# Weighted rows of a pair of slots: one product and two additions in place of four operations with a factor

## The chip, the cores and the metric

The kernel runs on one core of a Trainium2 chip. A core has five engines with instruction streams of their own: TensorE (PE, its weight loads PEld), VectorE (DVE), ScalarE (ACT), GpSimd (POOL) and SyncE (SP). DVEq is the sequencer of VectorE, which reads VectorE's instructions in order, works out addresses and waits for semaphores. The metric is the device time of one execution in microseconds (us).

## What is computed

Four graph layers over 4096 nodes with 128 features, each with a layer norm, a ReLU and a residual. The change lies in the last layer, an attention with two heads of 64 features:

```python
conv = jnp.einsum('nd,hdf->hnf', x, kernels)
a_self = jnp.einsum('hnf,hf->hn', conv, att_kernels[:, :F])
a_neigh = jnp.einsum('hnf,hf->hn', conv, att_kernels[:, F:])
scores = jax.nn.elu(a_self[:, :, None] + a_neigh[:, None, :], alpha=1.0)
mask = jnp.exp(adj * NEG_BIG) * NEG_BIG
p = jax.nn.softmax(scores + mask[None, :, :], axis=-1)
out = jnp.einsum('hnm,hmf->hnf', p, conv)
return out.transpose(1, 0, 2).reshape(N, H * F)
```

For each node and head this is a weighted mean of its neighbours' rows of `conv`; numerator and denominator are summed together, the denominator as a 65th column of ones.

## The kernel before

The nodes are sorted by their number of neighbours. The 12 x 128 nodes with the most are handled densely, as three blocks of 512 columns against all 32 tiles of rows: 96 steps (`STEPS`), written out one by one for each engine. The other 20 tiles of 128 nodes (`FAR`) have short lists; for them two neighbours' rows at a time, a pair of slots, are gathered and added with their weights. One such pair for one tile is a turn; there are 80 (`TURNS`), and `beside(g)` places them beside the dense steps 12 to 71, one or two to a step.

A dense step g: TensorE multiplies the scores of a tile (`rank3`, L988), ScalarE takes an exponential (`grow`, L755), VectorE bends it (`score`, L1525, 1024 elements), ScalarE takes the second exponential (`weights`, L759), VectorE masks it with the adjacency (`masked3`, L1531, 1024 elements), TensorE sums (`weigh3`, L1001). A ring of five buffers lets TensorE and ScalarE run ahead of VectorE by up to some steps.

A turn s: GpSimd gathers two rows of 132 float32 for each of 128 nodes into `landed` (L607, one indirect DMA per slot, four pairs of slots in turn): 2 x 65 columns of the two heads, and two score terms. VectorE loads the turn's tile number i into a register (`value_load`, L1552) and adds the score terms (`reach_out`, L1554, 4 elements); ScalarE, VectorE, ScalarE make the four weights `gain4` of them (L771, `bend` at L1562, L775); VectorE adds the two weighted rows to the tile's sum `sum3` (`gain`, L1566 to L1576): for each of two slots and two heads one operation, a 65-column piece times its weight, plus the sum. The sum of tile i is addressed through the register.

VectorE's program of a step, in order: `reach_out` of the step's turns, `score` of the next step, `bend`, `masked3`, `gain` of the step's turns. `gain` waits for the weights (semaphore `press4`) and, through `gained`, for the turn before; between its two slots it waits for the first slot's operations. `gained` is raised once per slot. GpSimd waits for `gained` before it gathers into the slots that turn s-4 used (L620). After steps 39 and 71 VectorE finishes a dense block (`finish`, L1547); after step 72 it divides the sums (`late_turns`, L1587) and `leave_row` (L1597) writes out the 20 tiles beside the last steps. There are no more than 80 turns here, so the loop in `late_turns` is not entered.

Of the kernel before, what the change touches and what calls it, by code (L numbers as in the profile page):

```python
# [5 lines left out]
P = 128  # L6
F = 128
N = 4096
T = N // P
HEADS = 2  # L10
FH = F // HEADS
# [30 lines left out]
ALU = mybir.AluOpType  # L42
# [53 lines left out]
def build(nc, x, adj_t, w0, b0, beta, w2t, b2, k3, att, out):  # L96
    with ExitStack() as ctx:
# [5 lines left out]
        def sem(name):  # L103
            if name not in sems:
                sems[name] = ctx.enter_context(nc.semaphore(name))
            return sems[name]
# [19 lines left out]
        def view(at, nbytes, dt):  # L126
            v = arena[:, at // 4:(at + nbytes) // 4]
            return v if dt == F32 else v.bitcast(dt)
# [79 lines left out]
        sum3 = view(16384, (FAR + 1) * (F + 2) * 4, F32).rearrange("p (i c) -> p i c", c=F + 2)  # L208
        landed = view(27308, LAND * ROW3 * 4, F32).rearrange("p (s c) -> p s c", c=ROW3)
# [37 lines left out]
        gain4 = small[:, 64:80].rearrange("p (r c) -> p r c", r=4)  # L247
# [56 lines left out]
        def tile(a, i):  # L304
            return a[:, bass.ds(i, 1), :].rearrange("p o f -> p (o f)")

        def col(a, i):
            return a[:, bass.ds(i, 1)]
# [731 lines left out]
        def _(dve):  # L1040
            c = Tally(sem("dve_chain"))
# [11 lines left out]
            for t in range(T):  # L1053
                ins = nc.vector.tensor_scalar(key_diag[:, t, :], ident[:], key_col, float(2 ** t), ALU.mult, ALU.mult)
# [84 lines left out]
            for g, (g0, i0, i1) in enumerate(GROUPS):  # L1139
                cells = member[:, spot[g]:spot[g + 1]].rearrange("p (k i) -> p k i", k=CLASSES)  # L1140
                ins = nc.vector.tensor_tensor(
                    cells, order[:, i0:i1].unsqueeze(1).to_broadcast([P, CLASSES, i1 - i0]),
                    grid[:, 0:CLASSES].unsqueeze(2).to_broadcast([P, CLASSES, i1 - i0]), ALU.is_equal)
# [164 lines left out]
            with dve.Fori(0, J // 2) as g2:  # L1308
                for u in range(2):
# [4 lines left out]
                    for k in range(4):  # L1314
                        i = g2 * 8 + u * 4 + k
                        ins = nc.vector.scalar_tensor_tensor(tile(xr, i), tile(pooled, i), col(none, i),
                                                             tile(xr, i), ALU.add, ALU.add)
# [117 lines left out]
            with looped(dve, T // 2, (c, 6)) as b:  # L1435
                for u in range(2):
                    i = b * 2 + u
# [126 lines left out]

            def gain(s, r, first, i):
                dve.wait_ge(sem("press4"), s + 1)  # L1566
                dve.wait_ge(sem("gained"), s * 2 + 1)
                for k in range(2):
                    if k:
                        dve.wait_ge(sem("gained"), s * 2 + 2)  # L1570
                    for h in range(HEADS):
                        to = sum3[:, bass.ds(i, 1), h * (FH + 1):(h + 1) * (FH + 1)].rearrange("p o c -> p (o c)")
                        ins = nc.vector.scalar_tensor_tensor(  # L1573
                            to, landed[:, first + k, h * (FH + 1):(h + 1) * (FH + 1)],
                            gain4[:, r, k * HEADS + h:k * HEADS + h + 1], to, ALU.mult, ALU.add)
                    ins.then_inc(sem("gained"), 1)  # L1576

            def late_turns():

                turns = dve.value_load(control[0:1, 1, 4:5], min_val=1, max_val=FAR * KEEP // 2)  # L1580
                with dve.If(turns > TURNS):
                    with dve.Fori(TURNS, turns) as s:
                        i = reach_out(s, 0, 0, "late", s - (TURNS - 1))
                        bend(s, 0)
                        gain(s, 0, 0, i)
                c.wait(dve)
                c.up(nc.vector.reciprocal(per_row, sum3[:, 0:FAR, :].rearrange("p i (h c) -> p i h c", h=HEADS)[:, :, :, FH]))  # L1587
                c.wait(dve)
                nc.vector.memset(zero_col, 0.0).then_inc(sem("sum3"), 1)
# [14 lines left out]
            for g in range(STEPS):  # L1604
                if g == FIRST_STEP:
                    dve.wait_ge(sem("own3"), 16 * FAR)
                for s in beside(g):
                    first = 2 * s % LAND
                    tiles[s] = reach_out(s, s % 4, first, f"landed{first // 2}", 2 * s // LAND + 1)
                if g + 1 < STEPS:  # L1610
                    score(g + 1, (g + 1) % 2, (g + 1) % RING)
                for s in beside(g):
                    bend(s, s % 4)
                masked3(g, g % RING, adj8[:, g % T:g % T + 1, g // T * NB:(g // T + 1) * NB])
                for s in beside(g):
                    gain(s, s % 4, 2 * s % LAND, tiles[s])
                if g % T == 7 and g > T:
                    dve.wait_ge(sem("x_block"), g // T * 16)
                    finish(g // T - 1, (g // T - 1) % 2)
                if g == TURN_STEPS:  # L1620
                    late_turns()
                if TURN_STEPS < g <= TURN_STEPS + FAR:
                    leave_row(g - TURN_STEPS - 1)
# [39 lines left out]
```

## Time and profile before

| | us |
|---|---|
| median of 3 runs | 2254.11 (2253.97 to 2254.55) |
| the profiled execution | 2253.56 |
| its span, first to last instruction | 2251.9 |
| last layer's loop, its steps with turns | 1909 to 2178 of the span |

Over the span PE is busy 71%, DVE 71%, ACT 31%, POOL 39%; the chain of work that ended last is 42% PE and 20% DVE over all layers. How to read the rows further down: times are us from the span's start unless marked ns; "xN" is a count; `out<-in` names the tiles; "idle before" is the engine's idle time just before the instruction, "<-" what ended it; "issue" is time in which the engine waited for nothing that the profile shows. L1573 is line 1573 of the kernel.

### The profile page before, as it was taken

How to read it: one execution, taken by the hardware profiler on the slowest of the kernel's cores; microseconds unless marked ns; L12 is line 12 of the kernel's file. 1: busy time of each engine (PE TensorE's matmuls, PEld its weight loads, DVE VectorE, ACT ScalarE, POOL GpSimd, SP SyncE). 2: the span in 40 equal slices, each digit the busy share in tenths (PEclk: the TensorE clock that was granted, in tenths of full speed). 3: DMA queues.
4: the chain of work that ended last, by engine and by line, in shares of the span. 5: the costliest groups of instructions: out<-in, count | busy, mean ns of one | idle time of the engine just before them, and what ended most of it. 6: DMA issues, size and time to landing. Idle time of an engine off the chain costs nothing.

```text
span 2251.9 us, 36119 instructions
## 1 busy us (share of the span) xinstructions
PE 1600.0 (71%) x10085; PEld 1098.0 (49%) x10085; DVE 1594.7 (71%) x3640; ACT 695.7 (31%) x1055; POOL 871.7 (39%) x995
## 2 busy tenths in 40 slices
PE   4999930366666660039999999985998785666667
PEld 3666620355555550027777777864555781111111
DVE  5899951799989993177777777777223626888898
ACT  4666300000000000015444444433000205666666
POOL 0000023566666667403444444530000106555545
PEclk9999965555555555559999999996999697788889
DMA  4999520311111111400000000000000202222211
GB/s 118 316 325 326 190 43 9 73 42 43 42 42 42 43 43 50 71 0 1 1 0 0 0 0 0 1 3 1 1 1 1 83 4 16 40 41 51 40 41 43
DMA packets 112282, 123.11 MB, mean 55 GB/s; under 512 B 22162, under 2 KB 100146, under 8 KB 111928
## 3 DMA queue, kind: packets, MB, share of 16 engines
q1 hardware_dynamic: 91774, 82.98, 12.5%
q0 software_dynamic: 20416, 38.94, 8.1%
q8 instruction: 53, 0.87, 0.2%
q14 instruction: 39, 0.32, 0.0%
HBM read 110.55 MB, written 11.31 MB: 54 GB/s over the span
## 4 chain that ended last, share of the span: by engine, by line
PE 42%; DVE 20%; issue 20%; DVEq 8%; DMA 4%; POOL 4%; ACT 1%; SPq 1%; POOLq 0%; ACTq 0%
PE ps L917 10%; PE ps L923 9%; PE ps L826 8%; PE ps L498 8%; DVE arena L1573 3%; DVEq L1275 3%; PE ps L976 3%; PE ps L841 2%; DVE arena L1531 2%; DVE arena L1525 2%; DVE ps L1267 1%; DVE arena L1278 1%; POOL sorted_lists L536 1%; DMA arena<-v_table,index_now 1%; POOL small L616 1%
## 5 line engine op out<-in xcount | busy, mean ns | idle before, releaser
L881 PE MATMUL ps<-ident_bf,arena 128*128 128x128 bf16 x2272 | 268.1, 313 | 203.9 <-DVE small L1267 169.9
L558 POOL DMA_INDIRECT arena<-v_table,index_now x320 | 304.1, 950 | 160.0 <-DVE arena L1278 93.3
L584 POOL TENSOR_SCALAR arena<-arena,small 128x512 f32<-128x512 f32 x256 | 232.9, 910 | 331.3 <-PE ps L923 244.6
L881 PEld LDWEIGHTS ps<-ident_bf,arena 128*128 128x128 bf16 x2272 | 230.9, 146 | 241.3 <-DVE small L1267 206.7
L923 PEld LDWEIGHTS ps<-arena 128*128 128x128 f32 x2048 | 268.0, 192 | 97.7 <-issue 58.8
L917 PE MATMUL ps<-arena 128*128 (+1 forms) x512 | 289.9, 649 | 2.7 <-DVE arena L1348 2.7
L725 ACT ACTIVATE arena<-arena,small 128x512 f32<-128x512 f32 x256 | 206.9, 813 | 272.7 <-DVE arena L1359 272.7
L923 PE MATMUL ps<-arena 128*128 128x129 f32 x2048 | 270.5, 275 | 2.5 <-DVE arena L1364 2.5
L1001 PE MATMUL ps<-arena 128*65 128x512 f32 x384 | 225.9, 720 | 47.5 <-DVE arena L1531 47.3
L1359 DVE TENSOR_TENSOR arena<-arena,ps 128x512 f32<-128x512 f32 x256 | 174.5, 685 | 94.7 <-POOL arena L584 63.8
L607 POOL DMA_INDIRECT arena<-head_rows,arena x160 | 152.8, 955 | 196.7 <-DVE arena L1573 84.7
L826 PE MATMUL ps<-arena,adj 128*128 128x385 bf16 x1024 | 212.6, 331 | 9.8 <-DVEq L1058 9.8
L1364 DVE TENSOR_TENSOR arena<-arena,adj 128x512 f32<-128x512 f32 x256 | 181.3, 708 | 32.2 <-ACT arena L725 32.2
L1099 DVE MAX8 arena<-ps 128x8 f32<-128x512 f32 x256 | 177.0, 692 | 10.4 <-PE ps L841 7.4
L1267 DVE CUSTOM_DVE_ANT_0 ps<-arena,ps,small 128x2048 f32<-128x2048 f32 x71 | 167.2, 2355 | 16.9 <-issue 14.7
L498 PE MATMUL ps<-arena,adj 128*128 128x384 bf16 x1024 | 170.0, 328 | 6.8 <-DVEq L1434 6.8
L1267 DVE CUSTOM_DVE_ANT_0 ps<-arena,ps 128x2048 f32<-128x2048 f32 x71 | 163.0, 2296 | 15.7 <-issue 14.0
L667 ACT ACTIVATE adj<-arena 128x1024 f32 x120 | 126.8, 1057 | 75.1 <-DMA arena<-adj_t 75.1
L1278 DVE TENSOR_TENSOR arena<-arena 128x128 f32 x320 | 93.0, 291 | 70.7 <-DMA arena<-v_table,index_now 59.9
L498 PEld LDWEIGHTS ps<-arena,adj 128*128 128x128 fp8e4 x1024 | 100.0, 98 | 76.6 <-issue 9.6
L917 PEld LDWEIGHTS ps<-arena 128*128 128x128 f32 x512 | 133.4, 307 | 5.2 <-issue 5.0
L1525 DVE SCALAR_TENSOR_TENSOR arena<-arena,ps 128x1024 f32<-128x1024 f32 x96 | 116.4, 1214 | 13.7 <-ACT arena L755 13.4
(245 smaller groups left out, 1950.6 us busy)
## 6 DMA issues: line engine op xcount, KB each, us to landing
arena<-adj_t SPq DMA_DIRECT2D x128, 512.0 KB, 5.4
arena<-v_table,index_now POOLq DMA_INDIRECT x320, 2.6
arena<-head_rows,arena POOLq DMA_INDIRECT x160, 2.6
head_rows<-arena SPq DMA_DIRECT2D x1, 2112.0 KB, 6.7
v_table<-arena POOLq DMA_DIRECT2D x32, 64.0 KB, 4.6
arena<-v_table SPq DMA_DIRECT2D x1, 2048.0 KB, 8.8
x_rows<-arena SPq DMA_DIRECT2D x1, 2048.0 KB, 14.0
arena<-x_in SPq DMA_DIRECT2D x1, 1792.0 KB, 11.2
```

Of the source, the lines that this page charges most:

```text
L498: ins = nc.tensor.matmul(ps[:, u, 0:width], adj8[:, t, i * P:(i + 1) * P], src[:, t, 0:width], start=(t == 0), stop=(t == T - 1))
L558: pool.indirect_dma_start(gathered[:, s % SLOTS, :], None, table, bass.IndirectOffsetOnAxis(index_now[:, s:s + 1].bitcast(U32), 0)).then_i ...
L584: nc.gpsimd.tensor_scalar(work[:, t % 4, :], inv_bc[:, j * NB:(j + 1) * NB], neg_eps_inv[:, t:t + 1], 1.0, ALU.mult, ALU.add).then_inc(sem ...
L725: nc.scalar.activation(work[:, u, :], work[:, u, :], ACT.Exp, bias=nbeta, scale=beta_col).then_inc(sem("exp1"), 1)
L826: ins = nc.tensor.matmul(ps[:, i % 2, 0:3 * F + 1], adj8[:, t, i * P:(i + 1) * P], gs[:, t, 0:3 * F + 1], start=(t == 0), stop=(t == T - 1))
L881: ins = nc.tensor.matmul(ps[:, 4 * half + t // 4, (t % 4) * P:(t % 4 + 1) * P], column[:, tt:tt + 1].to_broadcast([P, P]), ident_bf[:], st ...
L917: nc.tensor.matmul(ps[:, u, :], spread(ht, t), blk(ht, j), start=True, stop=True).then_inc(sem("dot1"), 1)
L923: ins = nc.tensor.matmul(sums1(b, s)[:, 0:F + 1], work[:, u, s * P:(s + 1) * P], tile(hp, t)[:, 0:F + 1], start=(first and s % 2 == 0), st ...
L1001: ins = nc.tensor.matmul(ps[0:FH + 1, 4 + b * 2 + h, :], cp[:, t, h, :], work3[w][:, h, :], start=(t == 0), stop=(t == T - 1))
L1099: nc.vector.max(slots[:, u, k * 8:(k + 1) * 8], ps[:, 4 + k % 4, :]).then_inc(sem("ranked"), 1)
L1267: nc.vector.tensor_tensor_reduce(shown, vt[:, half * HB:(half + 1) * HB], shown, 1.0, rowmax if half else 0.0, ALU.mult, ALU.max, row_top[ ...
L1364: nc.vector.tensor_tensor(w, w, adj_u8[:, bass.ds(tt * 4 + u, 1), bass.ds(j * NB, NB)].rearrange("p o n -> p (o n)"), ALU.mult).then_inc(s ...
```

## The change

In `gain` the four operations "piece times weight plus sum" go. One product multiplies the rows of both slots, both heads, in place in `landed` with the four weights, each repeated over 65 columns; it raises a new semaphore `weighted4`. Then two additions, one per slot, add 130 columns each to the tile's sum. The wait for the turn before (`gained`) moves from the front of the group to the first addition, which also waits for the product; the second addition waits for the first. `gained` is raised twice per turn as before.

```diff
             def gain(s, r, first, i):
                 dve.wait_ge(sem("press4"), s + 1)
-                dve.wait_ge(sem("gained"), s * 2 + 1)
+                rows = landed[:, first:first + 2, 0:F + 2].rearrange("p k (h c) -> p k h c", h=HEADS)
+                by = gain4[:, r, :].rearrange("p (k h o) -> p k h o", k=2, o=1).to_broadcast([P, 2, HEADS, FH + 1])
+                nc.vector.tensor_tensor(rows, rows, by, ALU.mult).then_inc(sem("weighted4"), 1)
+                to = sum3[:, bass.ds(i, 1), :].rearrange("p o c -> p (o c)")
+                dve.wait_ge(sem("weighted4"), s + 1)
                 for k in range(2):
-                    if k:
-                        dve.wait_ge(sem("gained"), s * 2 + 2)
-                    for h in range(HEADS):
-                        to = sum3[:, bass.ds(i, 1), h * (FH + 1):(h + 1) * (FH + 1)].rearrange("p o c -> p (o c)")
-                        ins = nc.vector.scalar_tensor_tensor(
-                            to, landed[:, first + k, h * (FH + 1):(h + 1) * (FH + 1)],
-                            gain4[:, r, k * HEADS + h:k * HEADS + h + 1], to, ALU.mult, ALU.add)
-                    ins.then_inc(sem("gained"), 1)
+                    dve.wait_ge(sem("gained"), s * 2 + 1 + k)
+                    nc.vector.tensor_tensor(to, to, landed[:, first + k, 0:F + 2], ALU.add).then_inc(sem("gained"), 1)
```

## Rows read from the trace of the kernel before

**Rows 1.** Busy us of each engine in two stretches; columns: stretch, length, engines.

```profile
1909.00:2178.00 269.00, 179.99 (x374) 41.64 (x375) 232.11 (x613) 166.36 (x283) 145.11 (x152) 0.81 0.20 41
2178.00:2252.00 74.00, 54.79 (x149) 14.02 (x147) 65.18 (x107) 48.85 (x46) 42.14 (x40) 0.98 0.16 47
```

**Rows 2.** The chain that ended last, by line, 1905 to 2180 us.

```profile
by line: issue 34.3%; DVE arena L1573 26.6%; DVE arena L1531 9.2%; DVE arena L1525 9.1%; DVEq L1552 5.4%; DVE small L1554 5.3%; DVE small L1562 4.4%; DVEq L1573 1.8%; DVEq L1554 1.7%; DVE arena L1547 1.0%; DMA small<-self_terms,control 0.8%
```

**Rows 3.** Groups by line, DVE, 1909 to 2178: count, busy us, mean ns, idle before.

```profile
L1573 DVE SCALAR_TENSOR_TENSOR arena<-arena,small 128x65 f32 x320 | 77.1, 282 | 7.4 <-DVE arena L1573 4.6
L1531 DVE SCALAR_TENSOR_TENSOR arena<-arena,adj 128x1024 f32<-128x1024 f32 x60 | 72.9, 1215 | 0.0
...
L1554 DVE TENSOR_TENSOR small<-arena,small 128x4 f32<-128x4 f32 x80 | 14.6, 182 | 36.2 <-issue 28.2 <-DMA small<-self_terms,control 8.0
```

**Rows 4.** Timeline of DVE, two one-turn steps: start us, us, instruction, [idle before].

```profile
1957.27 1.21 DVE L1531 SCALAR_TENSOR_TENSOR arena<-arena,adj 128x1024 f32<-128x1024 f32 x1
1958.41 0.99 DVE L1573 SCALAR_TENSOR_TENSOR arena<-arena,small 128x65 f32 x4
1959.66 0.20 DVE L1554 TENSOR_TENSOR small<-arena,small 128x4 f32<-128x4 f32 x1 [0.27 <-issue]
...
1962.16 0.27 DVE L1573 SCALAR_TENSOR_TENSOR arena<-arena,small 128x65 f32 x1
```

**Rows 5.** Timeline in narrow windows: first three of the four at 1958.41.

```profile
1958.41 0.27 DVE L1573 SCALAR_TENSOR_TENSOR arena<-arena,small 128x65 f32 x1
...
1958.60 0.27 DVE L1573 SCALAR_TENSOR_TENSOR arena<-arena,small 128x65 f32 x1
...
1958.91 0.29 DVE L1573 SCALAR_TENSOR_TENSOR arena<-arena,small 128x65 f32 x1
```

**Rows 6.** Line 1552 on DVE's sequencer: ns min/median/max, first and last start.

```profile
L1552 DVEq TENSOR_LOAD <-turn_tile x80: 299/302/317, 1909.1 to 2173.6; - x80
L1552 DVEq FUSED_REGOPS  x80: 190/190/218, 1909.5 to 2174.0; - x80
```

**Rows 7.** Timeline of DVE, a step with two turns.

```profile
1963.43 0.19 DVE L1554 TENSOR_TENSOR small<-arena,small 128x4 f32<-128x4 f32 x1 [0.28 <-issue]
1964.20 0.16 DVE L1554 TENSOR_TENSOR small<-arena,small 128x4 f32<-128x4 f32 x1 [0.58 <-issue]
...
1966.69 1.00 DVE L1573 SCALAR_TENSOR_TENSOR arena<-arena,small 128x65 f32 x4
1967.91 1.01 DVE L1573 SCALAR_TENSOR_TENSOR arena<-arena,small 128x65 f32 x4 [0.23 <-DVE arena L1573]
1969.20 0.20 DVE L1554 TENSOR_TENSOR small<-arena,small 128x4 f32<-128x4 f32 x1 [0.27 <-issue]
```

**Rows 8.** Chain of waits between that step's two groups: start us, us, what.

```profile
1967.70 0.03 issue
1967.72 0.02 DVEq L1567
1967.74 0.05 issue
1967.79 0.07 DVEq L1573
1967.87 0.05 issue
```

**Rows 9.** Groups by line and shape: float32 operations on two tensors.

```profile
L1176 DVE TENSOR_TENSOR arena<-arena,ps 128x360 f32<-128x360 f32 x1 | 0.5, 530 | 0.1
L1176 DVE TENSOR_TENSOR arena<-arena,ps 128x216 f32<-128x216 f32 x1 | 0.4, 380 | 0.1
...
L1509 DVE TENSOR_TENSOR arena<-arena 128x128 f32<-128x128 f32 x1 | 0.3, 294 | 0.0
```

**Rows 10.** Layer 2: timeline of DVE, and line 1442 on its sequencer.

```profile
1598.26 0.56 DVE L1440 TENSOR_REDUCE arena<-ps 128x128 f32<-128x384 f32 x1 [3.30 <-PE ps L498]
1598.96 0.35 DVE L1443 SCALAR_TENSOR_TENSOR arena<-arena,small,b2s 128x128 f32<-128x128 f32 x1
...
L1442 DVEq ALU_OP  x1: 40/40/40, 1598.3 to 1598.3; - x1
```

**Rows 11.** Group of GpSimd's gathers, 1909 to 2178; and their time to landing.

```profile
L607 POOL DMA_INDIRECT arena<-head_rows,arena x152 | 145.1, 955 | 114.2 <-DVE arena L1573 84.7 <-issue 29.6
...
DMA to landing us min/median/max: 2.5/2.6/10.5
```

## The prediction

> **What bounds the kernel now.** The change touches one function, which runs only inside the last layer's loop, so the first thing to read is that loop's stretch alone. The steps that carry turns (a turn is one pair of gathered slots) lie between 1909 and 2178 us of a span of 2251.9 us. There VectorE is busy 232 of 269 us, TensorE 180, ScalarE 166 and GpSimd 145 [rows 1]: VectorE is the fullest engine, but 37 us of it are idle, so what that idle time is decides. The chain of waits answers it: in this stretch the chain that ends last consists of VectorE's own instructions, of VectorE's sequencer (DVEq) and of "issue", in which nothing that the profile shows is waited for; TensorE and ScalarE have no share worth a line [rows 2]. The groups of instructions say where the idle time stands: 28.2 us lie before L1554, the first operation of a turn, with releaser "issue", and 4.6 us, 20 times, before L1573, the four weighted additions that the change replaces [rows 3]. So two things set the time of this stretch: what VectorE executes, and how soon its sequencer brings the next turn's first operation. Whatever the change adds to either between the start of one turn's L1573 and the next operation goes into the time in full.
>
> **A turn's end before, step by step.** One turn in a step: the big operation L1531 starts at 1957.27, L1573 at 1958.41, and the next turn's L1554 at 1959.66 after 0.27 us of idle "issue" time [rows 4], thus 1.25 us from the first weighted addition to the next turn. In the following step it is 1962.16 to 1963.43, 1.27 us [rows 4, 7]. I take 1.26. Within it, the second of the four starts 0.19 us after the first though the first lasts 0.27: neighbours without a wait overlap. The third starts 0.31 us after the second, since it waits until the second has ended (1958.87) and then needs some 0.03 us more [rows 5]. From the third's start to L1554 are 0.75 us. This is not VectorE's work but its sequencer's: L1552 loads the turn's tile number into a register (0.30 us), works out an address (0.19), and more register work follows [rows 6]. A step with two turns shows that chain by itself: its two L1554, which have only the load of the second number between them, start 0.77 us apart (1963.43 and 1964.20) with 0.58 us idle [rows 7]. So the next turn begins 0.75 us after the last operation for whose release the sequencer had to wait. Today this is the third of four, and the fourth runs in the shadow of the load.
>
> In a step with two turns, the first group starts at 1966.69, the second at 1967.91, the next turn at 1969.20 [rows 7]: 1.22 and 1.29 us. The 0.23 us between the groups are a wait for the group before (0.03 us to pass it), its own instruction, and a register operation of 0.07 with 0.05 us behind it until the addition starts [rows 8].
>
> **The change part by part.** Removed per turn: four operations of 65 elements with a factor from memory, 0.28 us each [rows 3]. Added: one product of 260 elements and two additions of 130.
>
> *Durations.* Products and sums of two float32 tensors stand in the trace at 128 elements (0.294 us), 216 (0.380) and 360 (0.530) [rows 9]: 1.04 ns per element between the last two. So 260 elements cost 0.38 + 44 x 1.04 ns = 0.43 us, 130 cost 0.30. The product's operands have more dimensions and a repeated factor, which no row of this size shows; from below, 0.38 (the 216-element row), from above 0.53 (the 360-element row). I take 0.43.
>
> *Order.* The product no longer waits for the turn before, only for its factors, and needs no register, as it works in place in the landed rows; it can start where the first weighted addition did. The first addition waits for the product, and its target lies at the loaded tile number, so a register operation stands ahead of it. Between today's two groups the register operation comes behind the wait of L1567, under the line of the operation that uses the address, L1573, and not under L1572, which describes the target [rows 8]; I therefore expect it behind the product's end: 0.03 us for the wait, then 0.07 + 0.05. Another place shows the same: L1440 ends at 1598.82, and L1443, which waits for it and uses a register, starts at 1598.96, 0.14 us later [rows 10]. Bounds: 0.03 (address ready early) and 0.23 (a wait of its own ahead of it as well, as between two groups [rows 7, 8]). I take 0.15. The second addition waits for the first: 0.03, and needs no new register, as the third and fourth of today don't.
>
> *Sum for a turn alone in its step.* 0.43 + 0.15 + 0.30 + 0.03 = 0.91 us from the product's start to the second addition's. Only then does the sequencer get to the next load: + 0.75 = 1.66 us against 1.26, that is 0.40 us more. VectorE would stand idle some 0.45 us of it instead of 0.27.
>
> *Two turns in a step.* The second product waits for nothing that is late, so it starts behind the second addition, at 0.91 + 0.21 (the pitch of small neighbours, 0.19 by [rows 5], a little more for 130 elements) = 1.12 instead of 1.22: 0.10 gained. The second group then takes 1.66 instead of 1.29: 0.37 lost. Net 0.27 us.
>
> *All of it.* 60 steps of L1531 hold 80 turns, 20 of them two [rows 3], so 40 hold one. In two steps (one of each sort) the end of a block follows and not a turn; there only the additions' later start counts, some 0.2 and 0.1 us. 39 x 0.40 + 19 x 0.27 + 0.3 = 15.6 + 5.1 + 0.3 = 21.0 us more. The profiled execution took 2253.56 us (span 2251.9 and 1.7 outside it), so 2274.6; the median of the runs shown is 0.55 us higher, so 2275.1 us.
>
> The Trainium skill ("VectorE: DVE Perf Modes", section "The DRAIN you can't avoid") advises to cut the number of operations and not the semaphores, as a semaphore after each operation cost nothing extra in its measurement. This speaks for the change; the rows disagree here, 0.31 us from start to start with the wait against 0.19 without [rows 5]. What the time would be by it is the third rival.
>
> *What is costed at nothing.* GpSimd's gathers wait for the count that the second addition raises; that count comes some 0.2 us later within a turn. GpSimd idles 84.7 us waiting for it, and a pair of gathers (two issues of 0.95 us and 2.6 us until it lands, about 5 us) has the two to three steps until its turn comes, over 7 us [rows 11, 4]. Were that cover gone, up to 0.2 x 80 = 16 us more. ScalarE's two small operations follow VectorE and are ready early; nothing of theirs moves. TensorE has 89 of the 269 us free [rows 1]. Its granted clock averaged 0.81 there, between 1.2 and 2.4 GHz, and 0.98 behind it, where steps are shorter; if it entered that last stretch at the low level, a few us could be lost there. I add 4 us to the upper bound for it. No DMA instruction is moved.
>
> **Rivals.**
> First, *the address is ready early*: the register operation runs during the product. Then the first addition starts 0.12 us sooner: 39 x 0.28 + 19 x (0.27 - 0.24) + 0.2 = 11.7 us, 2266 us. For it: where a turn is alone in its step, L1573 starts without idle time, so its address is worked out during L1531 [rows 4]. Against it: the weights that it waits for are ready by then, and the product will not be. Chance 0.10.
>
> Second, the other side, *the sequencer reads on while an operation waits*: the load of the next tile number, which after the change stands right behind a waiting addition (today another addition stands between), would run under the product and the first addition. If the wait also sits on the addition rather than on its register operation, only VectorE's work is left: 0.43 + 0.03 + 0.30 + 0.03 + 0.21 = 1.00 us per turn, 0.26 less than today for 39 turns and 0.22 + 0.29 less for 19 pairs: 20 us faster, 2234 us. If the register operation still waits for the product, the load starts behind it at 0.6 us, the next turn at 1.37: 39 x 0.11 - 19 x 0.02 = 4 us more, 2258 us, no change that can be told. The point that decides is whether a sequencer instruction right behind a waiting operation starts before that operation does. The row against it: L1440 waited 3.30 us for TensorE, and L1442, the register instruction directly behind it, started with it at 1598.3 and not during the wait [rows 10]. Chances 0.05 and 0.04. The Trainium skill ("Perfetto Trace Analysis", section "DVE / Act Engine Instruction (TENSOR_ADD, Activation, etc)") has the sequencer free to fetch the next instruction as soon as an operation is pushed into a wait queue; that is this rival, and the row of L1442 disagrees.
>
> Third, *waits on the own engine cost nothing, only operations count*: then the three start 0.34 and 0.21 us apart, the next load behind them: 0.55 + 0.75 = 1.30 against 1.26 for a single turn, and for a pair of turns 0.76 + 1.30 against 1.22 + 1.29: 39 x 0.04 - 19 x 0.45 = 7 us less, 2247 us. Against it the pitches of [rows 5]. Chance 0.02.
>
> Fourth, *the product with its repeated factor runs at half the rate*: 260 x 1.04 ns more, 0.27 us x 80 = 22 us on top, 2297 us. No row shows such a rate for float32. Chance 0.03.
>
> **How the numbers follow.** The forecast, 2275 us, has 0.74, with 2281 at its upper end if a separate wait instruction stands ahead of the register operation as well (0.23 in place of 0.15: 0.08 x 80 = 6 us); 0.02 are left for the late clock. The range goes from 2264, under the first rival, to 2284: the forecast's upper end and most of the clock's 4 us. What a measurement of this kernel can tell from no change is about 0.2%, 4.5 us. Slower by more: forecast, first and fourth rival and the clock, 0.89; within: 0.04; faster: 0.07.
>
> **What would show it.** If the steps are right, the profile of the changed kernel has: a product of about 0.43 us and two additions of about 0.30 per turn; 0.15 us between the product's end and the first addition; about 0.91 us from the product's start to the second addition's and 1.66 to the next L1554; idle time before L1554 of about 0.45 us per turn with releaser "issue" (some 38 us in all, against 28.2); no more idle time between two groups of a step; and the stretch from 1909 on longer by 21 us, all else alike. The prediction is wrong if L1552's load starts before the second addition does, if the register operation lies under the product, or if the stretches outside 1909 to 2178 change.

## The result and the profile after

The changed kernel takes 2272.18 us (2272.01 to 2272.63), the kernel before 2254.04 beside it: a ratio of 1.0081, 95% interval 1.0063 to 1.0098, 18.1 us slower. The forecast was 2275, 21 slower. The span of the profiled execution went from 2251.9 to 2270.5 us.

VectorE's groups from 1909 us to the end of the turns, which answer to [rows 3] (line, shape, count | busy us, mean ns | idle before, with what ended it); in the changed kernel L1569 is the product, L1574 are the two additions:

```profile
L1574 DVE TENSOR_TENSOR arena<-arena 128x130 f32 x160 | 47.3, 296 | 15.5 <-DVE arena L1569 12.7
L1569 DVE TENSOR_TENSOR arena<-arena,small 128x260 f32<-128x260 f32 x80 | 34.4, 430 | 0.0
L1554 DVE TENSOR_TENSOR small<-arena,small 128x4 f32<-128x4 f32 x80 | 13.0, 163 | 46.1 <-issue 39.3 <-DMA small<-self_terms,control 6.8
L1562 DVE SCALAR_TENSOR_TENSOR small<-small 128x4 f32<-128x4 f32 x80 | 10.8, 155 | 0.0
```

The same view of before has one line that was not shown yet:

```profile
L1562 DVE SCALAR_TENSOR_TENSOR small<-small 128x4 f32<-128x4 f32 x80 | 12.1, 172 | 0.0
```

Three things are to be read here. The weighted rows now keep VectorE busy for 47.3 + 34.4 = 81.7 us in place of 77.1, though there are 240 operations in place of 320. Added up one by one, the four small ones last 320 x 282 ns = 90.2 us; they overlapped, and of the three the second and third must wait. Of the idle time, 12.7 us lie between product and first addition, 0.16 us in each turn. And the idle time before a turn's first operation, with releaser "issue", rose from 28.2 to 39.3 us.

VectorE's timeline of a step with two turns and of a step with one, which answers to [rows 7] and [rows 4]:

```profile
1955.37 0.42 DVE L1569 TENSOR_TENSOR arena<-arena,small 128x260 f32<-128x260 f32 x1
1955.95 0.62 DVE L1574 TENSOR_TENSOR arena<-arena 128x130 f32 x2 [0.16 <-DVE arena L1569]
1956.49 0.42 DVE L1569 TENSOR_TENSOR arena<-arena,small 128x260 f32<-128x260 f32 x1
1957.07 0.63 DVE L1574 TENSOR_TENSOR arena<-arena 128x130 f32 x2 [0.16 <-DVE arena L1569]
1958.16 0.16 DVE L1554 TENSOR_TENSOR small<-arena,small 128x4 f32<-128x4 f32 x1 [0.46 <-issue]
...
1960.59 0.46 DVE L1569 TENSOR_TENSOR arena<-arena,small 128x260 f32<-128x260 f32 x1
1961.20 0.62 DVE L1574 TENSOR_TENSOR arena<-arena 128x130 f32 x2 [0.15 <-DVE arena L1569]
1962.29 0.16 DVE L1554 TENSOR_TENSOR small<-arena,small 128x4 f32<-128x4 f32 x1 [0.47 <-issue]
```

From a product to the next turn it is 1.70 us in the step with one turn (1.26 before). With two turns, 1.12 us lie between the products (1.22 before) and 1.67 from the second to the next turn (1.29 before).

The chain of waits in the step with one turn shows whose time that is (start us, us, what; DVEq is VectorE's sequencer):

```profile
1960.59 0.47 DVE arena L1569
1961.06 0.03 issue
1961.09 0.07 DVEq L1574
1961.15 0.05 issue
1961.20 0.31 DVE arena L1574
1961.51 0.02 issue
1961.53 0.29 DVE arena L1574
1961.83 0.02 DVEq L1552
1961.85 0.03 issue
1961.88 0.19 DVEq L1552
```

The register operation of L1574 starts 0.03 us behind the product's end and not beside it; the second addition starts at 1961.53, and L1552, the load of the next turn's number, is what the chain follows after it, to L1554 at 1962.29, 0.76 us behind that start.

L1554 runs from 1909.1 to 2192.5 us here, from 1909.9 to 2174.4 before: the stretch of the turns grew by 18.9 us. The rest of the span behind it is 78.0 us here, 77.5 before. Busy us of each engine in the two stretches, as in [rows 1]:

```profile
1909.00:2196.00 287.00, 196.78 (x375) 43.49 (x376) 231.80 (x530) 165.01 (x283) 145.98 (x152) 0.73 0.19 38
2196.00:2270.00 74.00, 56.15 (x149) 14.17 (x147) 65.45 (x110) 48.77 (x46) 41.29 (x40) 0.95 0.16 47
```

VectorE is as busy in the longer stretch as it was in the shorter one (231.8 and 232.1 us): the 4.6 us more of the weighted rows don't show in it, as the small operations L1554 and L1562 last 2.9 us less and neighbours of different lines overlap. In sum, what was added is standing.

### The profile page after: what moved, and what is told of

The parts are those of the page before. It is cut to its first block, busy times and chain, and to the rows that moved or that the text cites. A ratio compares the mean times of both kernels' runs of the same rounds, so it can differ in the third digit from the quotient of the medians.

```text
span 2270.5 us, 35959 instructions
## 1 busy us (share of the span) xinstructions
PE 1618.5 (71%) x10085; PEld 1100.0 (48%) x10085; DVE 1594.3 (70%) x3560; ACT 694.7 (31%) x1055; POOL 871.1 (38%) x995
## 3 DMA queue, kind: packets, MB, share of 16 engines
q1 hardware_dynamic: 91774, 82.98, 12.1%
## 4 chain that ended last, share of the span: by engine, by line
PE 42%; DVE 22%; issue 18%; DVEq 8%; POOL 4%; DMA 4%; ACT 1%; SPq 0%; POOLq 0%; ACTq 0%
PE ps L917 10%; PE ps L923 9%; PE ps L826 8%; PE ps L498 7%; DVE arena L1525 4%; DVEq L1275 3%; PE ps L976 3%; PE ps L841 2%; DVE arena L1531 2%; DVE arena L1574 2%; DVE arena L1569 1%; DVE ps L1267 1%; POOL sorted_lists L536 1%; DVE arena L1278 1%; POOL small L616 1%
## 5 line engine op out<-in xcount | busy, mean ns | idle before, releaser
L1001 PE MATMUL ps<-arena 128*65 128x512 f32 x384 | 242.1, 765 | 49.6 <-DVE arena L1531 49.5
L1001 PEld LDWEIGHTS ps<-arena 128*65 128x65 f32 x384 | 53.9, 163 | 159.7 <-DVE arena L1531 79.9
```

Source lines behind the costliest of these rows:

```text
L1001: ins = nc.tensor.matmul(ps[0:FH + 1, 4 + b * 2 + h, :], cp[:, t, h, :], work3[w][:, h, :], start=(t == 0), stop=(t == T - 1))
```

## The experiments

The theory: what counts in a turn is its chain of waits. Each wait for the own engine costs its place in the chain, and the next turn follows some 0.75 us after the last operation for whose release the sequencer stood still, because the load of the next number comes behind it. The rivals: only the number of operations counts; or only VectorE's work counts, with the load beside it.

| kernel | us | ratio to before, 95% interval |
|---|---|---|
| one product per slot | 2261.3 | 1.0033 (1.0020 to 1.0046) |
| before, finer waits | 2251.4 | 0.9992 (0.9982 to 1.0002) |
| before, load earlier | 2229.0 | 0.9890 (0.9873 to 0.9906) |
| changed, load earlier | 2227.4 | 0.9884 (0.9868 to 0.9901) |
| before, one write ahead of the gathers | 2254.5 | 1.0006 (0.9996 to 1.0015) |
| before, finer waits and load earlier | 2219.8 | 0.9855 (0.9838 to 0.9871) |
| one product per slot, load earlier | 2224.6 | 0.9879 (0.9862 to 0.9895) |
| before, four writes ahead of the gathers | 2251.9 | 0.9992 (0.9983 to 1.0002) |

The kernel before took 2253.0 to 2253.4 us beside these.

**One product per slot.** Against the changed kernel:

```diff
-                nc.vector.tensor_tensor(rows, rows, by, ALU.mult).then_inc(sem("weighted4"), 1)
+                for k in range(2):
+                    nc.vector.tensor_tensor(rows[:, k], rows[:, k], by[:, k], ALU.mult).then_inc(sem("weighted4"), 1)
...
+                    waits = [("weighted4", s * 2 + 1 + k), ("gained", s * 2 + 1 + k)]
+                    for name, value in (waits if k == 0 else waits[::-1]):
+                        dve.wait_ge(sem(name), value)
```

> The changed kernel with its one product split into one per slot: four operations per turn instead of three. Theory (the chain of own waits and the next turn's load decides): the first addition needs only the first product, so its wait and its register operation lie beside the second product; it starts some 0.45 us after the first product instead of 0.59, the next turn after 1.54 instead of 1.68: 0.14 x 80 turns = 11 us less than the changed kernel, 2261 us. Rival (operations count, waits cost nothing): one more operation, some 0.07 us x 80 = 6 us more, 2278 us.

It took 2261.3 us. VectorE's timeline of a step with one turn (L1570 the products, L1576 the additions):

```profile
1961.38 0.49 DVE L1570 TENSOR_TENSOR arena<-arena,small 128x130 f32<-128x130 f32 x2
1961.82 0.62 DVE L1576 TENSOR_TENSOR arena<-arena 128x130 f32 x2
1962.91 0.16 DVE L1554 TENSOR_TENSOR small<-arena,small 128x4 f32<-128x4 f32 x1 [0.47 <-issue]
```

The first addition follows the first product by 0.44 us, where it was 0.61, and the next turn comes after 1.53 in place of 1.70. One operation more over the same columns, and 11 us less: the number of operations does not decide.

**Finer waits in the kernel before.** The third weighted addition waits for the first, the fourth for the second, where the third waited for the first two:

```diff
                     for h in range(HEADS):
+                        if k:
+                            dve.wait_ge(sem("slot4"), s * 2 + 1 + h)
...
-                    ins.then_inc(sem("gained"), 1)
+                        ins.then_inc(sem("gained" if k else "slot4"), 1)
```

> The kernel before with finer waits: the third of the four weighted additions waits for the first only, the fourth for the second, so that all four can follow one another without a gap. VectorE's own work per turn shrinks by 0.11 us. Theory: the sequencer still stands at a wait for the second addition's end before it can load the next turn's number, so a turn alone in its step gains nothing, and only the 20 pairs of turns gain about 0.11 us each: 2 us, 2252 us; idle time before the next turn grows from 0.27 to some 0.38 us. Rival (VectorE's own work decides): 0.11 x 80 = 9 us less, 2245 us.

Its median is 2251.4 us against 2253.4, as the theory has it, though the interval holds 1; the rival's 2245 lies outside it. VectorE's groups in the stretch of the turns:

```profile
L1573 DVE SCALAR_TENSOR_TENSOR arena<-arena,small 128x65 f32 x320 | 69.8, 277 | 4.6 <-DVE arena L1573 4.6
L1554 DVE TENSOR_TENSOR small<-arena,small 128x4 f32<-128x4 f32 x80 | 14.0, 175 | 43.8 <-issue 35.8 <-DMA small<-self_terms,control 8.0
```

The weighted rows keep VectorE 7.3 us less (69.8 for 77.1), and the idle time before L1554 grew by 7.6 (35.8 for 28.2): VectorE's work was made smaller, and the load's chain gave it back as standing time.

**The load earlier, in both kernels.** `reach_out` takes the number as an argument, and the loop loads it a step ahead:

```diff
                 if g + 1 < STEPS:
                     score(g + 1, (g + 1) % 2, (g + 1) % RING)
+                for s in beside(g + 1)[:1]:
+                    tiles[s] = number(s)
...
                 masked3(g, g % RING, adj8[:, g % T:g % T + 1, g // T * NB:(g // T + 1) * NB])
+                for s in beside(g + 1)[1:]:
+                    tiles[s] = number(s)
```

> The kernel before with the number of each turn loaded a step earlier, the first of a step behind score, a second one behind masked3; so the load no longer stands between two turns. Theory: the next turn starts about 0.20 us after the last weighted addition instead of 0.56 (58 times) and 0.17 us after the first of a step instead of 0.79 (20 times): 21 + 12 = 33 us less, 2221 us, or up to 2228 if TensorE at its low clock becomes the limit. Rival (VectorE's own work decides, the load lies beside it): no change, 2254 us.

> The changed kernel with the same earlier loads. Theory: the next turn starts some 0.21 us after the second addition instead of 0.76 (58 times) and 0.17 instead of 0.77 after the first of a step (20 times): 32 + 12 = 44 us less, 2228 us. The distance to the kernel before with early loads is then only what the waits between product and additions cost, about 7 to 11 us instead of 18. Rival: no change against the changed kernel, 2272 us.

They took 2229.0 and 2227.4 us, 24 and 45 us less than without, where 33 and 44 were expected. The groups of the first operation of a turn (L1558 here), first in the kernel before with earlier loads, then in the changed one:

```profile
L1558 DVE TENSOR_TENSOR small<-arena,small 128x4 f32<-128x4 f32 x80 | 11.7, 157 | 21.6 <-DMA arena<-head_rows,arena 13.0 <-DMA small<-self_terms,control 8.6
```

```profile
L1558 DVE TENSOR_TENSOR small<-arena,small 128x4 f32<-128x4 f32 x80 | 11.7, 164 | 9.2 <-DMA small<-self_terms,control 8.7 <-DMA arena<-head_rows,arena 0.4 <-issue 0.2
```

The idle time "issue" is gone from both (28.2 and 39.3 us before), so it was the load. The kernel before gained less than expected, since a new wait appeared: 13.0 us for gathered rows (`head_rows`), of which the other has 0.4. GpSimd's gathers took 1.21 us on the average in the first and 1.17 in the second, against 0.96 in the kernel before [rows 11]. So the distance of 18 us between the two sets of operations is gone, but two things stand behind that. Summed over the steps from the turns' first to their last L1558, it is 91.1 us from the first weighted operation to the next turn in the changed kernel and 81.2 in the other: 10 us for the waits, as expected (7 to 11). The wait for gathered rows, always at the second turn of a step, covers them in the other kernel.

Why the gathers became longer stands in the trace: VectorE's `masked3` (L1531) holds them. Two of them, in the kernel before with earlier loads:

```profile
2012.19 1.22 DVE L1531 SCALAR_TENSOR_TENSOR arena<-arena,adj 128x1024 f32<-128x1024 f32 x1
2012.52 1.70 POOL L607 DMA_INDIRECT arena<-head_rows,arena  x1 [0.30 <-issue]
...
2015.51 1.22 DVE L1531 SCALAR_TENSOR_TENSOR arena<-arena,adj 128x1024 f32<-128x1024 f32 x1
2015.78 1.77 POOL L607 DMA_INDIRECT arena<-head_rows,arena  x1 [0.30 <-issue]
```

Of the 152 gathers, 54 start inside a `masked3` (from 0.02 us behind its start to 0.08 ahead of its end); they end 0.81 to 0.83 us after it, wherever in it they started, and last 1.69 us on the average; the other 98 last 0.95. Longer than 1.2 us are 2 gathers in the kernel before, 3 in the changed one, 48 and 40 in these two, and all of them start inside a `masked3`. Why so many now start there, and why VectorE waits for rows in the one kernel and not in the other, stays open.

**Both together.**

> The kernel before with both the finer waits and the earlier loads. Finer waits alone brought 2 us, since the load stood behind them; with the load gone from there they should bring VectorE's whole 0.11 us per turn: 9 us less than with earlier loads alone, 2220 us. Rival (GpSimd's gathers, for which VectorE waited 13 us in the kernel with earlier loads, are the limit by now): no change against it, 2229 us, and more waiting for gathers at the first operation of a turn.

2219.8 us, 1.5% less than before and the fastest of all. The finer waits, worth 2 us alone, bring 9 us once the load is out of their way. The gathers are still waited for, as the waits of VectorE in this kernel show (us in total, times, longest us), but they did not take the gain:

```profile
DVE small L1558 <- DMA arena<-head_rows,arena: 14.6, 11, 2.3
```

> The changed kernel with a product per slot and earlier loads: two products and two additions, whose waits lie partly beside one another. Theory: 0.14 us per turn less than the changed kernel with earlier loads, 11 us, 2216 us. Rival (the gathers are the limit): 2227 us, with VectorE waiting for gathers.

2224.6 us (2222.0 to 2227.1), 3 us less than with one product where 11 were expected: VectorE waits 10.6 us for gathered rows here, 0.4 us in the kernel with one product. From the first weighted operation to the next turn it is 80.6 us in all for 91.1, so the split saved what it was to save, and that wait took most of it back.

**The small operations.** L1554 and L1562, which the change doesn't touch, together keep VectorE busy for 13.0 + 10.8 us after and 14.6 + 12.1 before, 2.9 us less, which the forecast did not have. The timeline of before shows a gather starting with two of the slow ones, the second of them L1554 at 1959.66:

```profile
1957.15 0.20 DVE L1562 SCALAR_TENSOR_TENSOR small<-small 128x4 f32<-128x4 f32 x1
1957.16 0.94 POOL L607 DMA_INDIRECT arena<-head_rows,arena  x1 [0.30 <-issue]
...
1959.66 0.94 POOL L607 DMA_INDIRECT arena<-head_rows,arena  x1 [0.32 <-DVE arena L1573]
```

L1554 at 1959.66 lasts 0.20 us [rows 4], L1554 at 1964.20, with no gather near, 0.16 [rows 7]. A gather is called near here when it starts between 0.03 us ahead of the operation's start and 0.06 behind it: so it is at 52 of the 80 L1554 and 35 of the 80 L1562 of before, which last 0.19 us, the others 0.16; in the changed kernel at 2 and none. (The first expectation below counts up to the operation's end: 54 and 35, 3 and 2.) Two kernels were to move the gathers, by writes of zeros into columns that nobody reads any more:

```diff
                 pool.wait_ge(sem("gained"), 2 * (s - LAND // 2) + 3)
+                nc.gpsimd.memset(k3s[:, s:s + 1], 0.0)
```

> The kernel before with one small write on GpSimd between its wait and a pair of gathers, so that the gathers start later against VectorE's operations. In the kernel before a gather starts inside 54 of the 80 L1554 and 35 of the 80 L1562, and these last 0.19 us instead of 0.16; in the changed kernel 3 and 2. Theory (a gather that starts inside a small VectorE operation holds it up by some 0.03 us): with the gathers moved off, both lines last 0.16 us, and the time falls by up to 2.7 us, to 2251. Rival (the operation ahead, L1573 with its factor from memory, makes L1554 slow, and the gathers have no part): both lines stay at 0.18 and 0.17 us on the average and the time stays at 2254.

The gathers were not moved off: most of the write hid in time that GpSimd takes before a gather anyway, and at 51 and 34 of the small operations a gather is still near. The time is 2254.5 us, no change. But `reach_out` became slower, against both expectations, with the operation ahead as before (`bend` stayed at 172 ns):

```profile
L1555 DVE TENSOR_TENSOR small<-arena,small 128x4 f32<-128x4 f32 x80 | 15.6, 195 | 35.7 <-issue 27.7 <-DMA small<-self_terms,control 7.9
```

The near gathers start 0.023 us (median) behind the start of `reach_out` here, 0.001 before, and these operations last 214 ns in place of 192. In both kernels each small operation with a gather near ends 0.19 to 0.20 us after that gather's start, wherever its own start lies: its end goes with the gather. The other kernel has four such writes:

> The kernel before with four small writes on GpSimd between its wait and a pair of gathers. One write of 0.10 us was hidden in the 0.30 us that GpSimd needs anyway before a gather, and 51 of the L1554 and 34 of the L1562 still had a gather starting inside. Four should move the first gather by some 0.3 us, past L1554 and into L1525, and the second past L1562 into L1531. Theory (a gather that starts inside a small VectorE operation holds it up): L1554 and L1562 last about 0.16 us each on the average instead of 0.18 and 0.17, and the stretch of the turns is 2 to 3 us shorter. Rival (the operation ahead makes L1554 slow): durations as before, no change.

Its groups for the two lines (L1558 is `reach_out`, L1566 `bend`; L1577, the operation ahead of L1558, is as before):

```profile
L1558 DVE TENSOR_TENSOR small<-arena,small 128x4 f32<-128x4 f32 x80 | 13.0, 163 | 38.0 <-issue 28.7 <-DMA small<-self_terms,control 9.3
L1566 DVE SCALAR_TENSOR_TENSOR small<-small 128x4 f32<-128x4 f32 x80 | 11.8, 168 | 0.0
```

No gather is near `reach_out` any more (35 start late in it, 0.1 us or more behind its start), and it lasts 163 ns for 182, with the same operation ahead of it: a gather near its start makes it slow. 17 of the 80 `bend` still have one near; they last 212 ns, the other 63 156. The stretch from the first L1558 to the last is 262.6 us for 264.5. The median fell by 1.4 us; the interval holds 1, so the time alone would not show it.

## Why the prediction was right, step by step

**Durations.** Product 0.43, additions 0.30 expected; 0.430 and 0.296 measured. The rival of half the rate is excluded.

**The address.** 0.15 us between product and first addition were expected, 0.16 measured, 12.7 us in 80 turns. The register operation waits for the product, as taken; the first rival, 2266 us, falls. The kernel with one product per slot shows what hiding it brings together with the product's end: 11 us.

**The load.** The sequencer doesn't read on while the second addition waits: the load of L1552 starts 0.014 us (median) behind that addition's start, in the kernel before 0.015 behind the third weighted addition's. L1554 comes 0.76 us after that addition's start. The idle time was to be about 38 us and is 39.3. The second rival, which would have made the kernel faster or left it the same, falls; and the earlier loads show that this chain, not VectorE's work, held each next turn.

**Waits and operations.** The third rival, by which waits on the own engine cost nothing, gave 2247 us; the measured time is 25 us above it. The sentence of the Trainium skill that it leaned on ("VectorE: DVE Perf Modes", section "The DRAIN you can't avoid") was measured on eight copies in a row; here the trace disagrees: the kernel with one product per slot has four operations over the same columns as the three and is 11 us faster, as its waits lie beside other operations. That fewer operations keep VectorE busy for longer (81.7 us for 77.1) is weaker evidence, since the three pass over 520 columns in a turn and the four of before over 260. No run here shows what holds for longer operations.

**The sum.** A turn alone: 0.40 us more expected, 0.44 in the step shown and 0.42 in another (1.68 us, 1950.42 to 1952.10). A pair: 1.12 + 1.67 against 1.22 + 1.29, 0.28 for 0.27. With these, 39 x 0.42 + 19 x 0.28 + 0.3 = 22.0 us, slightly above the 21.0 of the forecast. The stretch grew by 18.9. Summed over the steps from the first L1554 to the last, the way from the first weighted operation to the next turn became 21.8 us longer, and the way from L1554 to L1531, with the small operations, 2.9 us shorter. This is the term of the forecast that was missing, since L1554 and L1562 were taken as unchanged. The terms of the sum were thus 0.8 us too small and the missing one 2.9 us the other way: the two errors partly cancel.

**What was costed at nothing.** GpSimd's later release cost nothing; no wait of VectorE for gathered rows appears after. TensorE's granted clock fell from 0.81 to 0.73 in the longer stretch, but from the last L1554 to the end of the span it is 78.0 us for 77.5, at 0.95 for 0.98 in the windows above: of the 4 us set aside for it at most 0.5 were needed.

## What to carry to other kernels

Where small operations depend on one another, lay out the chain with its waits before counting operations: fewer operations with a wait between each can be slower than more that overlap. Look in the trace for what the sequencer does behind the last wait; a register load there belongs ahead of the dependent work, and until it is moved, savings on the engine come back as standing time. Once it is moved, measure again, since the next limit (here the gathers, which a long operation of VectorE holds) stands close behind.

## What the runs showed of the hardware

A gather that starts near the start of a small VectorE operation sets that operation's end. In the kernel before, all 87 such `reach_out` and `bend` end 0.191 to 0.196 us after the gather's start, while they last anything from 0.167 to 0.204 us themselves; without a gather near they last 0.16. Moving the gathers brought `reach_out` back to 163 ns.

In the other direction a gather that starts inside `masked3` (two inputs, its buffer and the adjacency) ends 0.81 to 0.83 us after `masked3` does (54 gathers of the kernel before with earlier loads). The 24 that start inside `score` in the kernel before, which reads PSUM and is as long, last 0.94 us, as those do that meet nothing.

In the kernel before 125 of 152 gathers began within 0.06 us of the start of a VectorE operation, in the changed one 38. Within a pair the second gather starts 1.25 us (median) after the first in both, so VectorE's rhythm doesn't set the gathers' pace there; that the two paces were so nearly equal in the kernel before may be chance.

The Trainium skill ("SBUF — State Buffer", section "SBUF: two separate sides") describes a port pair that VectorE and GpSimd lock against each other, for the whole instruction of whichever starts first. The gathers inside `masked3` agree with that; the small operations do not, as they end 0.19 us after the start of a gather that lasts 0.94. No run here shows the port.
